# TTT projections and the mixture's gate as one stage, pipelined by chunk of tokens

### What is the reference?

```python
def ttt_linear(xn, wq, wk, wv, W1, b1, nw, nb, lr_w, lr_b, tid, pn_w, pn_b):
    XQ, XK, XV = (proj(wq), proj(wk), proj(wv))
    XQ, XK = (rotary(XQ, pos), rotary(XK, pos))
    lr = jax.nn.sigmoid(jnp.einsum('bnkc,hdc->bhnkd', Xc, lr_w) + lr_b[None, :, None, None, None])
    eta = token_idx[None, None, None, :, None] * (TTT_BASE_LR * lr / HEAD_DIM)
    def step(carry, inp):
        W1c, b1c = carry
        xq, xk, xv, et = inp
        Z1 = xk @ W1c + b1c
        grad = ln_l2_bwd(Z1, xv - xk, gamma, beta)
        attn = jnp.tril(xq @ xk.transpose(0, 1, 3, 2))
        Z1_bar = xq @ W1c - et * attn @ grad + (b1c - jnp.tril(et) @ grad)
        ...
    _, outs = jax.lax.scan(step, (W1_0, b1_0), (mb(XQ), mb(XK), mb(XV), eta.transpose(2, 0, 1, 3, 4)))
...
qg = xn @ gain_q_w.T
kg = xn @ gain_k_w.T
idx = jnp.clip(jnp.arange(Ll)[:, None] + jnp.arange(-WIN, WIN + 1)[None, :], 0, Ll - 1)
scores = jnp.einsum('blc,blwc->blw', qg, kg[:, idx, :]) / math.sqrt(D_MODEL)
gain = jax.nn.sigmoid(jax.nn.softmax(scores, -1).max(-1) * 4.0 - 2.0)[..., None]
out = z_long + gain * (z_ttt - z_long)
```

### Which lines change?

`ttt_project` and `gains` become one stage, `ttt_prepare`. Each chunk's seven projections are followed by the turning of the chunk before; a projection waits only for the reader of its own PSUM bank; the target's centring and its turning become one matmul (`kv` as the stationary side, `centre` as the moving one). Each chunk of turned rows is written and fetched back on its own. The score matmuls go in groups of three with one mask addition for each group, and the gate is broadcast by four matmuls of 512 columns. The chain's constants, its first two groups of operands, `krow` (now on GpSimd, by chunk) and the product-key weight product are made in this stage; the chain's constants are fetched during the scan. Several tiles share storage that is free at the time (the rotary tables lie in `raw` and `tokens`, the gate's projections in `zbar`). To fit, the scan's input stage has two staging tiles for its three selection matrices instead of three, and fetches the third when the first has been converted.

```diff
-def fetch_rows(sp, turned, rows, written, rows_read):
-def ttt_project(nc, dram, weights, weights_loaded, ident, xn, kT, qT, eta, turned, written, beside):
...
+def fetch_rows(sp, turned, rows, rows_read, c):
+    n = NMB // NCH
+    by_row = turned.rearrange("a (n m) (h e) -> a (m h) n e", m=MB, e=DH)
     for a in (1, 0):
+        sp.dma_start(rows[:, a, c * n:c * n + n], by_row[a, :, c * n:c * n + n]).then_inc(rows_read[c], 16)
+def ttt_prepare(nc, dram, weights, weights_loaded, constants, constants_loaded, ident, xn, kT, qT, rows, eta, kv, trig, gn, sc,
+                gain, chain, pk, turned, beside):
+    cos, sin = trig
+    qg, kg = gn
+    n_rows = NMB // NCH
+    groups = [(t, min(t + GROUP, TT)) for t in range(0, TT, GROUP)]
...
+        ev_ps = s.ps("ev", [D, 2, CH])
+        sc_ps = s.ps("sc", [D, CH])
+        banks = [sc_ps, sc_ps] + pr[0:4]
...
+        order, at = [], {}
+        for c in range(NCH):
+            order += [("q", c), ("k", c)]
+            if c:
+                order += [("row", c - 1), ("target", c - 1)]
+        order += [("row", NCH - 1), ("target", NCH - 1)]
+        for n, item in enumerate(order):
+            at[item] = n
...
+                    for x, name in ((cos, "cos"), (sin, "sin")):
+                        sp.dma_start(x[:, cols(c)], dram[name][:, cols(c)]).then_inc(trig_loaded[c], 16)
                     if c == 0:
+                        for x, name in ((w_q, "gn_q"), (w_k, "gn_k"), (band, "gn_band")):
+                            sp.dma_start(x[:], dram[name]).then_inc(S["gains_loaded"], 16)
+                        for x, name in ((g, "ttt_g_col"), (bn, "ttt_b_col"), (centre, "ttt_centre"),
+                                        (constants["mask_b"], "ttt_mask_b")):
+                            sp.dma_start(x[:], dram[name]).then_inc(S["norm_loaded"], 16)
...
                 sp.dma_start(lr_w[:].rearrange("p a b -> p (a b)"), dram["ttt_lrw"]).then_inc(S["lr_loaded"], 16)
+                fetch_product_keys(sp, dram, pk, S["pk_loaded"])
                 beside(sp)
+                for c in range(NCH):
+                    for a, item in ((1, "row"), (0, "target")):
+                        sp.wait_ge(S["ev_stored"], at[item, c] + 1)
+                        sp.dma_start(turned[a, cols(c), :].rearrange("(q p) d -> p q d", p=D),
+                                     token[:, a, :].rearrange("p (q d) -> p q d", d=D)).then_inc(written[c], 16)
+                    sp.wait_ge(written[c], 32)
+                    fetch_rows(sp, turned, rows, rows_read, c)
+            @block.gpsimd
+            def _(pool):
+                clear_ended(pool)
+                pool.memset(ones[:], 1.0).then_inc(S["set"], 1)
+                pool.memset(two[:], -2.0).then_inc(S["set"], 1)
...
+                pool.wait_ge(constants_loaded, CHAIN_LOADED)
+                pool.wait_ge(S["prep"], 1)
+                pool.wait_ge(S["rotated"], 2)
...
+                for q in range(2):
+                    chain_columns(nc.gpsimd, constants, chain, kT, qT, q, q).then_inc(S["prepared"], 1)
+                pool.wait_ge(S["eta_k_done"], 1)
+                for q in range(2):
+                    chain_em(nc.gpsimd, constants, chain, eta, q, q).then_inc(S["prepared"], 1)
+                    chain_bup(nc.gpsimd, constants, chain, eta, q, q).then_inc(S["prepared"], 1)
+                for c in range(NCH):
+                    x = rows[:, 1, c * n_rows:(c + 1) * n_rows]
+                    pool.wait_ge(rows_read[c], 32)
+                    nc.gpsimd.tensor_tensor(x, x, eta_k[:, c * n_rows:(c + 1) * n_rows].unsqueeze(2).broadcast_to(
+                        [RW, n_rows, DH]), ALU.mult).then_inc(S["krow_ready"], 1)
+                    if c == 0:
+                        pool.wait_ge(S["krow_ready"], 1)
+                        for q in range(2):
+                            chain_up(nc.gpsimd, constants, chain, rows, q, q).then_inc(S["prepared"], 1)
+            @block.tensor
+                def project(c):
+                    for j in range(5):
+                        if c:
+                            pe.wait_ge((S["cos_done"], S["sin_done"], S["cos_done"], S["sin_done"], S["kv_done"])[j],
+                                       (2 * c - 1, 2 * c - 1, 2 * c, 2 * c, c)[j])
+                        nc.tensor.matmul(pr[j][:], weights[j][:], xn[:, cols(c)], start=True,
+                                         stop=True).then_inc(S["projected"], 1)
+                    for x, w in (("q", w_q), ("k", w_k)):
+                        n = at[x, c]
+                        if n >= 2:
+                            pe.wait_ge(S["ev_stored"], n - 1)
+                        nc.tensor.matmul(ev_ps[:, n % 2, :], w[:], xn[:, cols(c)], start=True,
+                                         stop=True).then_inc(S["ev_ready"], 1)
...
+                def scores(k):
+                    lo, hi = groups[k]
+                    if k == 0:
+                        pe.wait_ge(S["lr_stored"], 1)
+                    elif k == 1:
+                        pe.wait_ge(S["sc_masked"], 1)
+                    else:
+                        pe.wait_ge((S["cos_done"], S["sin_done"], S["cos_done"], S["sin_done"])[k - 2],
+                                   2 * NCH - (k < 4))
+                    for t in range(lo, hi):
...
+                    mm.then_inc(S["sc_ready"], 1)
+                    if c == 0:
+                        for j in range(5):
+                            nc.tensor.matmul(pr[j][:], weights[j][:], xn[:, cols(0)], start=True,
+                                             stop=True).then_inc(S["projected"], 1)
+                        pe.wait_ge(S["gains_loaded"], 48)
+                        for x, w in (("q", w_q), ("k", w_k)):
...
+                        pe.wait_ge(S["lr_loaded"], 32)
+                        by_token = xn[:, 0:T].rearrange("p (n m) -> p m n", m=MB)
+                        for m in range(MB):
...
+                        mm.then_inc(S["lr_ready"], 1)
+                        pe.wait_ge(S["norm_loaded"], 64)
+                        continue
+                    project(c)
+                    turn_row(c - 1)
+                    turn_target(c - 1)
+                    if c == 2:
+                        pe.wait_ge(S["edges"], 1)
+                        scores(0)
+                pe.wait_ge(S["edges"], 2)
+                scores(1)
+                turn_row(NCH - 1)
+                for k in range(2, len(groups) - 1):
+                    scores(k)
+                turn_target(NCH - 1)
+                scores(len(groups) - 1)
+                pe.wait_ge(S["pk_loaded"], 64)
+                pe.wait_ge(S["sc_masked"], 4)
+                for x in range(GROUPS):
...
+                mm.then_inc(S["pk_ready"], 1)
+                pe.wait_ge(S["set"], 2)
+                pe.wait_ge(S["ev_stored"], len(order))
+                pe.wait_ge(S["sc_masked"], len(groups))
                 for c in range(NCH):
+                    pe.wait_ge(S["diag_ready"], c + 1)
+                    nc.tensor.matmul((pr[2], pr[3], pr[4], sc_ps)[c][:], ones[:], kv[:, cols(c)], start=True,
+                                     stop=True).then_inc(S["out_ready"], 1)
+            @block.scalar
+                def store(x, c):
+                    n = at[x, c]
+                    dst = {"q": qg[:, cols(c)], "k": kg[:, WIN + c * CH:WIN + (c + 1) * CH], "row": token[:, 1, :],
+                           "target": token[:, 0, :]}[x]
+                    act.wait_ge(S["ev_ready"], n + 1)
+                    if x in ("row", "target") and c:
+                        act.wait_ge(written[c - 1], 32)
+                    nc.scalar.activation(dst, ev_ps[:, n % 2, :], ACT.Copy).then_inc(S["ev_stored"], 1)
+                def exps(k):
+                    act.wait_ge(S["nmx_ready"], k + 1)
+                    for t in range(*groups[k]):
...
+                    x.then_inc(S["ex_ready"], 1)
+                store("q", 0)
+                store("k", 0)
                 act.wait_ge(S["lr_ready"], 1)
+                nc.scalar.activation(eta[:, 0:NMB], sc_ps[0:RW, 0:NMB], ACT.Sigmoid, bias=lr_b[:]).then_inc(S["lr_stored"], 1)
+                for c in range(1, NCH):
+                    for x, k in (("q", c), ("k", c), ("row", c - 1), ("target", c - 1)):
+                        store(x, k)
+                exps(0)
+                store("row", NCH - 1)
+                exps(1)
+                store("target", NCH - 1)
+                for k in range(2, len(groups)):
+                    exps(k)
+                act.wait_ge(S["inv_ready"], 1)
+                act.wait_ge(S["set"], 2)
+                nc.scalar.activation(gcol[:], inv[:], ACT.Sigmoid, scale=4.0, bias=two[:]).then_inc(S["g_ready"], 1)
+                act.wait_ge(S["pk_ready"], 1)
+                for x in range(2):
+                    nc.scalar.activation(pk["w"][:, x * CH:(x + 1) * CH], pr[x][:], ACT.Copy).then_inc(S["pk_stored"], 1)
```

(123 more changed lines are left out.)

373 lines of the change are left out of this document (115 added, 258 removed).

### What did one profiled run look like?

The page is one execution under the profiler, slowest core; times in us unless marked ns, Lnnn a source line. Parts: engine busy times, 40 slices in busy tenths (PEclk is TensorE's granted clock), DMA queues, the critical chain, the costliest instruction groups (busy, mean ns, idle before and its releaser), DMA issues. The chain is left out here.

```text
span 1773.6 us, 30552 instructions
## 1 busy us (share of the span) xinstructions
PE 1222.7 (69%) x6920; PEld 727.1 (41%) x6920; DVE 1372.0 (77%) x6985; ACT 678.3 (38%) x1748; POOL 881.9 (50%) x1519
## 2 busy tenths in 40 slices
PE   4749958577778777867567777777777775543442
PEld 2114423122333332323366666666666663211221
DVE  5744445579898998964278888888888885699996
ACT  3312217664645546420323333333333333122232
POOL 1000001079899898950066666666666662044554
PEclk9759979778989898888655555555555555866665
DMA  2002203000000000010900000000000000000000
GB/s 82 1 0 62 67 5 83 8 0 1 0 1 1 0 0 1 1 54 13 108 1 0 6 6 0 6 3 3 6 0 6 6 0 7 1 4 6 5 5 8
DMA packets 73636, 25.11 MB, mean 14 GB/s; under 512 B 55668, under 2 KB 71014, under 8 KB 73366
## 3 DMA queue, kind: packets, MB, share of 16 engines
q1 hardware_dynamic: 73574, 24.48, 7.0%
HBM read 20.27 MB, written 4.19 MB: 14 GB/s over the span
## 5 line engine op out<-in xcount | busy, mean ns | idle before, releaser
L2168 DVE TENSOR_TENSOR_SCAN ls_st<-ls_a,ls_carry,ls_b_ps 128x512 f32<-128x512 f32 x192 | 234.7, 1265 | 27.3 <-ACT ls_a L2081 27.3
L1981 POOL TENSOR_TENSOR ls_qs<-ls_st,ls_qq 128x1024 f32<-128x1024 f32 x96 | 225.6, 2360 | 34.4 <-DVE ls_st L2168 19.7
L2020 PE MATMUL ls_y_ps<-ls_qs,top_ident 128*128 128x512 f32 x384 | 185.2, 629 | 7.4 <-POOL ls_qs L1981 7.4
L1414 ACT ACTIVATE tc_wb<-tc_state_ps 128x34 f32<-128x34 f32 x257 | 51.2, 199 | 329.1 <-PE tc_state_ps L1402 325.5
L1968 POOL TENSOR_TENSOR ls_a<-ls_sig,ls_nk 128x1024 f32<-128x1024 f32 x72 | 169.5, 2354 | 9.3 <-ACT ls_nk L2066 9.3
L1402 PE MATMUL tc_state_ps<-tc_grad,tc_up 128*64 128x17 f32 x1024 | 162.5, 268 | 0.0
L2081 ACT ACTIVATE ls_a<-ls_a 128x1024 f32<-128x1024 f32 x96 | 100.9, 1055 | 160.6 <-POOL ls_a L1968 124.9
L1402 PEld LDWEIGHTS tc_state_ps<-tc_grad,tc_up 128*64 128x64 f32 x1024 | 152.0, 227 | 0.0
L1390 PE MATMUL tc_p_ps<-tc_wb,tc_ab 128*64 128x17 f32 x512 | 93.7, 264 | 83.1 <-DVE tc_wb L1530 81.4
L1307 POOL COPY tc_raw<-l1t_kT 128x32 f32 (+1 forms) x66 | 18.0, 273 | 224.2 <-PE tc_state_ps L1402 224.2
L1383 PE MATMUL tc_p_ps<-tc_wb,tc_kq 128*64 128x17 f32 x1024 | 108.2, 277 | 30.3 <-ACT tc_wb L1414 30.3
(11 more groups left out here) (431 smaller groups left out, 3671.7 us busy)
## 6 DMA issues: line engine op xcount, KB each, us to landing
l_moe_w<-in_moe_w SPq DMA_DIRECT2D x34, 192.0 KB, 2.3
turned_scratch<-tp_token SPq DMA_DIRECT2D x8, 256.0 KB, 2.3
l1t_rows<-turned_scratch SPq DMA_DIRECT2D x2, 1024.0 KB, 20.3
emb_ids_i<-in_ids SPq DMA_DIRECT2D x1, 1024.0 KB, 4.8
tp_cos<-in_cos SPq DMA_DIRECT2D x4, 256.0 KB, 3.7
tp_sin<-in_sin SPq DMA_DIRECT2D x4, 256.0 KB, 5.0
hidden_scratch<-l1t_zbar SPq DMA_DIRECT2D x8, 128.0 KB, 3.2
l1t_tokens<-hidden_scratch SPq DMA_DIRECT2D x8, 128.0 KB, 2.1
```

The source lines that it names most:

```text
L1981: nc.gpsimd.tensor_tensor(qs[n % QS][:], st[n % ST][:], qq[:, 2 * p:2 * p + 2, :], ALU.mult).then_inc(S["qs_ready"], 1)
L2020: mm = nc.tensor.matmul(y_ps[:], ident[:], qs[n % QS][:, j, :], start=False, stop=(p == PAIRS_N - 1 and j == 1))
L2168: V.tensor_tensor_scan(st[n % ST][:, j, :], a_[p][:, j, :], b_ps[:, j, :], carry[:, k % NT, 2 * p + j:2 * p + j + 1], ALU.mult, ALU.add).t ...
```

### What were the times without the change?

| | us |
|---|---|
| median of 3 runs | 1777.13 |
| lowest, highest | 1776.16, 1780.2 |
| the profiled execution | 1775.84 |
| span of its core, first to last instruction | 1773.6 |

### Faster or slower?

New time over old: 0.9726, so faster.

The changed kernel takes 1728.23 us (median of 4 runs, 1723.97 to 1730.1) against 1776.72 us on the same chip: 0.9726 of the time, with a 95% interval of 0.9712 to 0.974, or 48.5 us less. The profiled execution took 1729.31 us, with a span of 1727.5 us (1775.84 and 1773.6 before).

What follows compares the result with a forecast made beforehand. The prediction took handovers, no engine, to bound the 120 us between scan and chain. Last chunk near 840 us, stage end near 855 and about 6 us more put the first step near 862, 46 us less: 1731 us, between 1718 and 1750.

Steps and rivals of the forecast that it cites:

- Handovers bound the stretch, no engine does: Between the scan and the chain's first step: 120 us held to be bound by handovers between engines, not by any engine.
- VectorE's waits for a chunk's projections: Stretch between scan and chain, kernel before: VectorE said to idle 6.4 us for a chunk's projections.
- The last turned chunk near 840 us: New joined stage: the last chunk of turned rows was expected to be ready near 840 us of the span.
- 45 us of TensorE's work: New stage: projections, turnings, learning rates, scores, product-key weights and broadcasts estimated at 45 us of TensorE at full clock.
- 10 us for the learning-rate weights and a lower clock: New stage: 10 us added for TensorE's early wait for the learning-rate weights and the lower clock after it.
- The tail behind it, 13 us by transfers and 12 us by the gate: After the last turned chunk: row transfers and GpSimd's product about 13 us, beside the gate's tail of about 12 us.
- stage over near 855 us: End of the new stage, after the transfers' and the gate's tails, expected near 855 us of the span.
- A handover, a table load and first matmuls, 6 us: Between the stage's end and the chain's first step: about 6 us remain, the chain's own preparation being gone.
- first step near 862: The chain's first step was expected near 862 us instead of 908, 46 us less.
- The 256 steps keep their pace: The chain: its 256 steps and everything behind them were expected to run at an unchanged pace.
- the late selection matrix costs nothing: The scan's input stage: the selection matrix fetched late lies beside convolution work and was expected to cost nothing.
- The feared loss, 0.2 us in each step: Chain, strongest way to end slower: other buffers and waits cost 0.2 us a step, 51 us, giving 1782 us; slower 0.03.

### Why was the prediction right?

The forecast was 1731 us, between 1718 and 1750, and the kernel took 1728.23 us. The main cause of the 48.5 us is overlap inside the stage between the scan and the chain: the stretch from the stage's start to the first chain step shrank from 120.0 to 73.8 us. Two kernels between the two split that. With only the removed work taken out of the old stages the kernel took 1763.04 us and the stretch is 109.0 us, so less work is worth 11 us. With everything in one stage, the fetches by chunk and the chain's preparation beside it, but the gate behind the rows, the kernel took 1739.16 us and the stretch is 84.8 us: another 24 us. With the gate interleaved by chunk, the kernel as changed, it is 73.8 us: 11 us more. Behind the rows, the gate left TensorE waiting 3.3 and 7.1 us for ScalarE's copies, which waited for writes to DRAM; interleaved, its projections fill such waits. In the changed kernel, fetching the rows whole costs 19.2 us again (1745.43 us) and making the chain's first operands in the chain 6.4 us (1735.21 us). These two are not further shares to be added, since what one undoing costs depends on what else is hidden, and how the 24 us divide among the things joined was not measured.

Joining also came with shorter matmuls. The same 212 matmul instructions kept TensorE busy for 68.4 us in the old stages with the work removed, at a mean granted clock of 0.78, and for 58.8 us in the changed kernel, at 0.85. How much of these 9.6 us lies on the path was not measured.

Point by point:

- **Handovers bound the stretch, no engine does.** Right for the kernel before, where TensorE was busy for 77.4 of the 120.0 us. In the kernel after it was busy for 58.8 of 73.8 us, and for 19.5 of 20 us in the middle of the stage. But VectorE's waits for a chunk's projections, one of the signs that the prediction read from, are worth nothing in the joined stage: with these waits put back the kernel took 1728.11 us, because the gate's projections keep TensorE busy while VectorE works. In the kernel before, TensorE waited for VectorE as well (5.71, 4.92 and 4.92 us), and what these waits cost there was not measured.
- **The last turned chunk near 840 us, from 45 us of TensorE's work and 10 us for the learning-rate weights and a lower clock.** The time came out: the last target's matmuls began at 843.2 us, and 2.9 us of that came in with the earlier stages. The 45 us did not. They were meant for the whole stage, and TensorE was busy for 56.4 us up to the chain's block. The forecast held because 43.0 us of this lay ahead of the last target and the other 13.4 us beside the tails. The wait for the weights was real, 6.2 us, and on the path: with these weights fetched early the stretch was 5.9 us shorter and the kernel took 1718.75 us. A lower clock after it cost nothing: the eight matmuls of the learning rates took 7.6 us at a granted clock of 0.79 in the changed kernel and 7.55 us before, in a stretch with the clock at 1.00. It cost 1.7 us ahead of the wait, where the first seven projections took 7.9 us at 0.79 and the next seven 6.3 us.
- **The tail behind it, 13 us by transfers and 12 us by the gate, stage over near 855 us.** This was the term that was most mis-sized. The transfers' tail took 17.5 us from the last target's matmuls to the end of the last product. The last chunk's writes, issued right behind the fetch of the chunk before, landed 6.8 us after the first of them was issued, where the first chunk's, with no fetch ahead of them, landed after 3.7 us. The gate's tail ended 1.7 us earlier, so it did not set the end.
- **A handover, a table load and first matmuls, 6 us; first step near 862.** From the end of the last product to the first step it took 4.0 us, so the first step came at 864.7 us, at 73.8 us from the stage's start where the forecast had 74. That the two agree so closely is luck. The forecast's moments leave 15 us from the last turned chunk to the end of the stage and 7 us from there to the first step, where 17.5 and 4.0 us were measured: errors of +2.5 and -3.0 us, nearly cancelled.
- **The 256 steps keep their pace, and the late selection matrix costs nothing.** The pace was 70.40 us for 32 steps and 70.86 before, 3.7 us in all on the good side. It is not the chain's new form: the kernel before with only the gate's and the turning's work cut had 70.40 as well. What sets which of the two paces a kernel gets stays open. The scan's input stage with the late matrix took 52.8 us in two profiles, as before; where it took longer, matmuls had run at a lower clock, and a kernel with the old staging showed the same.
- **The feared loss, 0.2 us in each step,** did not come: a step took 2.20 us, and 2.21 before.

One more delay stands in the changed kernel's rows. VectorE's program has the copy that waits for the gate's last projection ahead of the last chunk's rotary products. VectorE stood idle for 5.16 us for it, from 830.9 to 836.0 us, though the first two projections of that chunk were done at 831.1, and TensorE later waited 1.95 us for the last target. ScalarE could not have stored the last rows before 842.0 us in any case, when the writes of the chunk before had landed. What another order would give was not measured.

The strength of the fetch's effect has a simple reason in the rows. In the kernel with whole fetches 2 MB in pieces of 64 bytes took 21.6 us, or 97 GB/s, with the DMA engines busy throughout, while in the kernel after the rotary tables and weights, nearly all in rows of 2 KB and more, came at 254 GB/s in the stretch from 799 to 805 us. The Trainium skill, in "DMA: Bandwidth & Descriptors", section "Why small descriptors are slow (HBM only)", puts this down to a fixed overhead for each packet; the trace agrees in direction, and no run here separates the causes. Splitting the fetch does not make it cheaper; it lets three quarters of it run under matmuls.

### What carries over to other kernels?

When independent branches follow one another as stages, count what each leaves idle, and join them before speeding any of them up: here cutting work was worth 11 us and joining 35. Look which engine sets the pace before valuing a wait: in the joined stage VectorE's 3.3 us of idle time for a chunk were worth nothing, because other work kept TensorE busy. And when a branch moves earlier, look at what it used to hide: the fetch, free under the old gate, would have cost 19 us if it had not been split by chunk.

### What was not expected of the hardware?

- The learning rates' matmuls read 256 columns with a step of eight float32 elements, and took 7.55 us for eight of them at a granted clock of 1.00, 0.94 us each, where a projection over 512 adjoining columns takes 0.86 us. So a column cost about twice as much, and a clock of 0.79 did not make it slower (7.6 us). The Trainium skill, in "SBUF — State Buffer", section "Door 1: The DMA port swizzle", says that SBUF has lines of 16 bytes and that crossing to a new line with each access is paid for; that agrees with the numbers, but the step alone was not varied here.
- VectorE and GpSimd held each other up in float32 work on SBUF, and it was the instruction that started second that became long. VectorE's instruction at 841.09 us, all of it in SBUF, took 2.04 us, where it takes 0.55 us elsewhere, and ended 0.3 us after GpSimd's row product (840.45 to 842.84). That product in turn had started 0.1 us after a VectorE addition and took 2.39 us instead of 1.93, while the addition kept its 0.69 us. In the kernel before, GpSimd's copy of 32 columns took 4.41 us and ended 0.1 us after VectorE's product of 4.53 us. In the kernel with that product moved back into the chain, the copy started only after it and took 0.21 us.
